# Slot numbers ahead of the z products, row transposes behind the next mixing, and a window of four dispatch scatters, in a fused two-layer kernel with a mixture of experts

## Chip, cores and metric

One core of a Trainium2 chip. The metric is the device time of the program in microseconds, as the median of several runs. The kernel is written by hand for each engine; engines meet only at semaphores.

## What is computed

2048 rows (64 sequences of 32) of width D = 256. Cut to what matters:

```python
# layer 0: a 32x32 mixing of the positions of each sequence (8 matrices to choose from), then a soft mixture
out = einsum('bct,bcd->bdt', x, w[subjects]) + b[subjects][:, :, None]
h = relu(out @ W1 + b1)
alpha = softmax(h @ W2 + b2)                        # 8 components
x1 = x + sum_k alpha_k * U_k (V_k out)              # rank 64 each
# layer 1: a 256x256 projection for each sequence (16 to choose from), then top 6 of 64 experts
c = x1 @ W[id] + b[id]
scores = softmax(c @ gate_w.T); w, idx = top_k(scores, 6); w = w / w.sum()
pos = rank of each (row, choice) within its expert, in row order; kept where pos < 384
y[row] += w * (silu(c @ w_gate[e].T) * (c @ w_up[e].T)) @ w_down[e].T     # 176 wide
result = x1 + y + (silu(c @ sh_gate.T) * (c @ sh_up.T)) @ sh_down.T       # shared part, 352 wide
```

## The kernel before, in words

**Groups.** Everything ahead of the experts runs in four groups (`g`) of 512 rows, four tiles of 128 rows each. The eight PSUM banks are given out by hand. Each engine has its own program for a group; the order in each is the order of the text.

- TensorE, `group(g)`: the mixture's logits (from `hT`), `vx(1)`, `vx(2)` (V times the mixed rows), four small transposes of `als`, `vx(3)`, the spreading of alpha (`spread_alpha`), the U products of `z` (L945), then eight transposes of `x1T` to rows (L954), the projections `cond(0)` to `cond(3)`, their transposes `condT`, the router's logits, and `mix(g+1)`: the next group's mixing, its W1 layer (L912) and `vx(0)`. Last the ranks of the group's choices (L1008), which wait for the choice mask `M`. In the last group `mix` gives way to the first two pieces of the shared part, `shared_chunk(0, 0)` and `(0, 1)`.
- VectorE, `group(g)`: softmax of the mixture, `als` (alpha in three bf16 parts), the four `z` products, the two `x1T` additions, then for g > 0 `slots_of_choices(g-1)` (L696 to L699: slot numbers `sli` of the group before), two copies to `ctok`, top 8 and its indices, `mixed(g+1)` (half of `h0T`), the six one-hot masks `OH` (f32), their sum `M` (one reduction), the running counts `mc`, the choices' weights (L771 to L778), and `sa`, `sc` out of the ranks. In the last group `shared_hidden` stands among these, and the slots of group 3 come last.
- ScalarE: exponentials, `alT`, the spread alphas, two copies of the transposed rows to `base`, two copies to `ctok`, one to `cTs`, the router's exponentials, then `hidden(g+1)`.
- GpSimd dispatches: for each group 24 indirect DMAs (L493, "scatters"), each writing 128 rows of 272 f32 from `ctok` to `slot_rows` in HBM at slots `sli`. It first waits until the group before has landed whole, then for `s_pair`, then issues the 24 without a wait between them. `ctok` and `sli` hold two groups.
- SyncE loads the projections for each sequence (`cw`, 16 of 256 KB in each group), then the weights of the first 12 experts, fills the unused slots (L407), waits for all dispatches, and loads each expert's rows back (L421).

**Shared part.** 12 pieces `shared_chunk(g, s)` (L1024: gate and up, 128 of 352 columns), and four `shared_down(g)` (L1036). Each `shared_add` puts 512 rows into `base`. The experts wait for the last of them (`s_sb`).

**Experts.** 64 steps. A step turns an expert's rows (`tokens`, L1059), does gate and up (L1091) at one of four widths (160, 224, 288, 384), and down for the expert before (L1115, L1116). ScalarE and VectorE scale the rows (L599, L854), and GpSimd adds them to `acc` in HBM (L510). At the end SyncE loads `acc` back, VectorE adds it to `base` (L882), and four stores finish.

Of the kernel before, what the change touches and what calls it, by code (L numbers as in the profile page):

```python
# [28 lines left out]
G = 4  # L29
# [21 lines left out]
UE = 4  # L51
NW = 12
# [10 lines left out]
def program(nc, x, xT, idq0, idb0, idb1, w0, fs0, W1, b1, W2, b2, VT, UT, cW, cb, gT, wblk, wdt, sgu, sd, out):  # L63
    ctx = ExitStack()
    with ctx:
# [125 lines left out]

        hh = sb("hh", [P, 2, 2, CAP])
# [12 lines left out]
        GUB = [4, 0, 2]  # L205
# [58 lines left out]
        s_scat = [sem(f"rows_dispatched{q}") for q in range(2)]  # L264
# [29 lines left out]
        def by_pieces(eng, used, work, done):  # L294
# [15 lines left out]
            with eng.Else():  # L310
                with eng.If(used > H):
                    work(0, P)
                with eng.Else():
                    work(0, H)
                eng.sem_inc(done or s_tick, 32)  # L315

# [36 lines left out]
        def _(sp):  # L353
# [59 lines left out]
            sp.wait_ge(s_cp, TG * G)  # L413
            for e in range(UE, NW):
                weights(sp, e, e)
            for q in range(2):
                sp.wait_ge(s_scat[q], 16 * TOPK * TG * G // 2)
# [31 lines left out]
        def _(pool):  # L449
# [81 lines left out]
        def _(act):  # L531
            act.sem_inc(s_ys, 1)

            def hidden(g):
                act.wait_ge(s_mix, 2 * g + 1)
                act.activation(h0T[:, 0, :], bank[0][:, :], ACT.Copy).then_inc(s_h0, 1)
                for c in range(DC):
# [3 lines left out]
            def group(g):  # L541
# [9 lines left out]
                for h in range(2):  # L551
                    act.wait_ge(s_x1p, 2 * g + h + 1)
                    act.activation(base[:, g * TG + 2 * h:g * TG + 2 * h + 2, :],
                                   bank[4 + h][:, :].rearrange("p (t d) -> p t d", d=D), ACT.Copy).then_inc(s_base, 1)
                if g >= 2:
                    act.wait_ge(s_scat[g % 2], (g // 2) * 16 * TOPK * TG)
# [4 lines left out]
                act.activation(cTs[:, g, :, 0:2 * P], bank[0][:, :].rearrange("p (k n) -> p k n", n=2 * P), ACT.Copy).then_inc(s_cTa, 1)  # L561
                act.wait_ge(s_m8, g + 1)
                act.activation(Lm[:, :, :], Lm[:, :, :], ACT.Exp).then_inc(s_m8e, 1)
                act.activation(v8m[:, :, :], v8m[:, :, :], ACT.Exp).then_inc(s_m8e, 1)
                if g < G - 1:
                    hidden(g + 1)

            hidden(0)
            for g in range(G):
                group(g)  # L570
            for g in range(G):
                for c, (lo, n) in enumerate(SCH):
# [3 lines left out]
                    act.activation(sil[0:n, c, :], bank[GUB[c]][0:n, :], ACT.Silu).then_inc(s_sil, 1)  # L576

# [31 lines left out]
        def _(dve):  # L609
# [78 lines left out]
            def shared_add(g):  # L688
                for h in range(2):
                    dve.wait_ge(s_sdp, 2 * g + h + 1)  # L690
                    rows2 = base[:, g * TG + 2 * h:g * TG + 2 * h + 2, :]
                    v.tensor_tensor(rows2, rows2, bank[7 - h][:, :].rearrange("p (t d) -> p t d", d=D), ALU.add).then_inc(s_sb, 1)

            def slots_of_choices(g):

                link(v.tensor_tensor(sc[:, :], sc[:, :], sa[:, :], ALU.add))  # L696
                link(v.tensor_tensor(OH[:, :, :], OH[:, :, :], sc[:, :].unsqueeze(1).to_broadcast([P, TOPK, TG * E]), ALU.mult))
                link(v.reduce_sum(slf[:, :, :], OH[:, :, :].rearrange("p k (t e) -> p k t e", e=E), AX.X))
                v.tensor_copy(sli[:, g % 2, :, :], slf[:, :, :]).then_inc(s_pair, 1)  # L699

            def group(g):
# [26 lines left out]
                if g:  # L728
                    slots_of_choices(g - 1)
                if g >= 2:  # L730
                    dve.wait_ge(s_scat[g % 2], (g // 2) * 16 * TOPK * TG)
# [13 lines left out]
                v.tensor_tensor(v8m[:, :, :], v8[:, :, :], v8[:, :, 0:1].to_broadcast([P, TG, 8]), ALU.subtract).then_inc(s_m8, 1)  # L745
                for t in range(TG):
# [444 lines left out]
```

## Time and profile before

| | us |
|---|---|
| median of 3 runs | 566.84 |
| lowest, highest | 562.27, 567.12 |
| profiled execution: its own time | 562.16 |
| profiled execution: span | 560.5 |

The busy shares of the span are PE 88%, weight load 65%, VectorE 54%, ScalarE 33%, GpSimd 53%. The mean granted TensorE clock was 0.973 of full speed. The span has three parts: the groups, to about 163 us; the shared part, to about 229 us; and the experts, from about 233 us, with the last scatters and the stores after 535 us. A busy share says nothing of which engine the others wait for; that is read from the idle time in front of single instructions.

### The profile page before, as it was taken

What the parts mean: (1) busy time and instruction counts of PE and PEld (TensorE: products, weight loads), DVE (VectorE), ACT (ScalarE), POOL (GpSimd) and SP (SyncE); (2) the same over time, 40 slices, a digit from 0 to 9 for tenths busy, and PEclk for the clock granted to TensorE, in tenths of its full rate; (3) what the DMA queues carried; (4) which work ended last, traced back from release to release, by engine and by line L of the source; (5) the groups of instructions that cost most, each with busy time, mean ns of one, the idle gap of its engine ahead of it and who ended that gap; (6) DMA issues with size and microseconds to landing.
All of it is one profiled execution on the core that took longest, in us unless ns stands there. A gap on an engine that the chain in (4) does not pass through costs nothing.

```text
span 560.5 us, 10609 instructions
## 1 busy us (share of the span) xinstructions
PE 495.3 (88%) x2505; PEld 362.4 (65%) x2505; DVE 303.9 (54%) x817; ACT 187.7 (33%) x398; POOL 298.8 (53%) x249
## 2 busy tenths in 40 slices
PE   1989998998998999689999999999999999999810
PEld 1535435454354555577888988898889788889710
DVE  6734757559278422254555655664656664556425
ACT  0122122211231101043444555554555454445400
POOL 4001007747647477214776775757746565677540
PEclk9999999998999999899999999999999999999975
DMA  6847938759532772267989999999899999865378
GB/s 181 269 153 284 335 96 291 246 183 318 198 141 99 243 286 109 95 185 206 210 212 246 235 227 252 243 251 226 203 267 253 244 215 229 205 113 91 37 179 305
DMA packets 88184, 117.17 MB, mean 209 GB/s; under 512 B 14464, under 2 KB 74288, under 8 KB 88112
## 3 DMA queue, kind: packets, MB, share of 16 engines
q1 hardware_dynamic: 55456, 57.05, 32.5%
q0 software_dynamic: 21840, 30.18, 25.4%
q10 hardware_dynamic: 10816, 28.97, 16.7%
q8 instruction: 47, 0.77, 0.5%
q14 instruction: 25, 0.20, 0.1%
HBM read 78.88 MB, written 39.16 MB: 211 GB/s over the span
## 4 chain that ended last, share of the span: by engine, by line
PE 69%; DVE 13%; issue 6%; DMA 4%; POOL 4%; ACT 1%; SPq 1%; POOLq 1%; DVEq 0%; ACTq 0%
PE bank L1091 27%; PE bank L1116 9%; PE bank L1115 9%; PE bank L1059 5%; PE bank L945 5%; POOL slot_rows L493 4%; PE bank L895 4%; PE bank L966 3%; DVE M L759 2%; DMA slot_rows<-ctok,sli 2%; DVE OH L754 1%; PE bank L980 1%; DMA cw<-acc 1%; DVE sil L652 1%; DMA acc<-OH,sids 1%
## 5 line engine op out<-in xcount | busy, mean ns | idle before, releaser
L493 POOL DMA_INDIRECT slot_rows<-ctok,sli x96 | 95.9, 999 | 85.1 <-DVE sli L699 51.4
L510 POOL DMA_INDIRECT acc<-sil,sids x64 | 97.6, 1525 | 65.9 <-ACT sil L599 31.8
L510 POOL DMA_INDIRECT acc<-OH,sids x63 | 96.1, 1525 | 53.1 <-issue 31.1
L859 DVE TENSOR_TENSOR hh<-sg,bank 48x384 f32<-48x384 f32 x64 | 35.6, 556 | 55.8 <-ACT sg L586 46.8
L599 ACT ACTIVATE sil<-bank,wcol 128x256 f32<-128x256 f32 x64 | 29.7, 474 | 52.3 <-PE bank L1116 51.1
L599 ACT ACTIVATE OH<-bank,wcol 128x256 f32<-128x256 f32 x64 | 29.8, 474 | 51.8 <-PE bank L1116 49.7
L1059 PE MATMUL bank<-ident,cw 128*128 128x128 f32 x276 | 41.6, 277 | 5.4 <-SPq L315 5.4
L1059 PEld LDWEIGHTS bank<-ident,cw 128*128 128x128 f32 x276 | 34.6, 143 | 12.3 <-issue 6.1
L584 ACT ACTIVATE sg<-bank 128x384 f32<-128x384 f32 x64 | 31.4, 491 | 32.1 <-PE bank L1091 30.4
L1024 PE MATMUL bank<-cTs,sgus 128*128 128x512 f32 (+1 forms) x96 | 42.1, 593 | 0.0
L861 DVE TENSOR_TENSOR hh<-sg,bank 128x384 f32<-128x384 f32 x64 | 35.5, 554 | 2.6
L586 ACT ACTIVATE sg<-bank 48x384 f32<-48x384 f32 x64 | 30.9, 484 | 16.5 <-PE bank L1091 15.8
L895 PE MATMUL bank<-h0T,VTs 128*128 128x512 f32 x64 | 31.9, 633 | 0.0
L854 DVE TENSOR_SCALAR OH<-bank,wcol 128x256 f32<-128x256 f32 x32 | 15.5, 483 | 28.9 <-PE bank L1116 25.7
L1024 PEld LDWEIGHTS bank<-cTs,sgus 128*128 128x128 f32 (+1 forms) x96 | 17.2, 181 | 21.6 <-issue 21.4
L945 PE MATMUL bank<-z,UTs 128*128 128x512 f32 x64 | 29.6, 605 | 1.6 <-DVE z L723 1.6
L854 DVE TENSOR_SCALAR sil<-bank,wcol 128x256 f32<-128x256 f32 x32 | 15.5, 484 | 28.4 <-PE bank L1116 28.1
L1091 PE MATMUL bank<-xgT,wb 128*128 128x160 f32 (+3 forms) x144 | 26.0, 333 | 2.5 <-issue 2.5
L1116 PE MATMUL bank<-wt,hh 128*128 128x256 f32 x92 | 27.4, 379 | 0.0
L1091 PEld LDWEIGHTS bank<-xgT,wb 128*128 128x128 f32 (+1 forms) x144 | 23.3, 196 | 3.9 <-issue 3.7
L576 ACT ACTIVATE sil<-bank 128x512 f32<-128x512 f32 (+1 forms) x12 | 7.2, 596 | 49.0 <-PE bank L1024 49.0
L723 DVE TENSOR_TENSOR z<-spread,bank 128x512 f32<-128x512 f32 x16 | 10.6, 685 | 23.7 <-ACT spread L550 23.7
(225 smaller groups left out, 946.4 us busy)
## 6 DMA issues: line engine op xcount, KB each, us to landing
cw<-in_cW SPq DMA_DIRECT2D x64, 256.0 KB, 3.7
cw<-slot_rows SPq DMA_DIRECT2D x94, 136.0 KB
wb<-in_wblk ACTq DMA_DIRECT2D x10, 496.0 KB
slot_rows<-blank SPq DMA_DIRECT2D x72, 68.0 KB, 3.4
acc<-zrow POOLq DMA_DIRECT2D x2, 2048.0 KB
cw<-acc SPq DMA_DIRECT2D x8, 512.0 KB, 6.0
bd<-in_wblk ACTq DMA_DIRECT2D x8, 496.0 KB
z<-in_wblk ACTq DMA_DIRECT2D x8, 496.0 KB
```

The costliest lines, as they stand in the source:

```text
L493: pool.indirect_dma_start(slots_d, bass.IndirectOffsetOnAxis(sli[:, g % 2, k, t:t + 1], 0), ctok[:, g % 2, t, :], None, bounds_check=SLOTS ...
L510: pool.indirect_dma_start(acc[u % 2], bass.IndirectOffsetOnAxis(sids[0:rows, u % SR, j:j + 1], 0), yo[u % UE][0:rows, j, :], None, bounds_ ...
L599: act.activation(yo[u % UE][:, j, :], bank[5 + j][:, 0:D], ACT.Copy, scale=wcol[:, u % SR, j:j + 1]).then_inc(s_ys, 1)
L859: v.tensor_tensor(hh[0:FT, u % 2, 1, :], sg[0:FT, 1, :], bank[4][CU:CU + FT, 0:CAP], ALU.mult).then_inc(s_hh, 1)
L861: v.tensor_tensor(hh[:, u % 2, 0, :], sg[:, 0, :], bank[3][:, 0:CAP], ALU.mult).then_inc(s_hh, 1)
L895: last = mm(bank[4 + o][:, :], VTs[:, c, o * P:(o + 1) * P], h0T[:, c, :], start=c == 0, stop=c == DC - 1)
L945: last = mm(bank[o][:, :], UTs[:, c, o * P:(o + 1) * P], z[:, c, :], start=c == 0, stop=c == KC - 1)
L1024: last = mm(bank[GUB[s_] + a][0:n, :], sgus[:, c, a, lo:lo + n], cTs[:, g, c, :], start=c == 0, stop=c == DC - 1)
L1059: return tr(bank[c][:, j * P:(j + 1) * P], xg[:, u % UE, j, c * P:(c + 1) * P], ident[:, :])
L1091: ins = mm(bank[o][0:m, 0:n], w(b, c), xgT[u % UE][:, c, 0:n], start=c == 0, stop=c == DC - 1)
L1115: mm(o, hh[:, u % 2, 0, j * P:(j + 1) * P], down_first(u % NW), start=True, stop=False)
L1116: return mm(o, hh[:, u % 2, 1, j * P:(j + 1) * P], wt[u % NW], start=False, stop=True)
```

## The change

- `slots_of_choices` is cut in two. `slots_begun` stands behind the last `als` copy, ahead of the z products; `slots_summed` behind the second z product. It used to stand behind the two `x1T` additions.
- The one-hot masks become bf16 (`OHb`, in the memory of `xgT2`), and `M` comes from three bf16 additions instead of one reduction.
- `mixed(g+1)` stands ahead of the index search on VectorE, and ahead of the router's exponentials on ScalarE.
- The eight row transposes (`base_rows`) move behind the mixing of the next group, or behind `shared_chunk(0, 1)` in the last group; `base` is copied later. `cond` takes tiles 0 and 1 together, the first half of `x1T` first.
- `vx(3)` is cut in two; its second half stands behind the first two `spread_alpha`.
- In the last group the slots come ahead of `shared_hidden(0, 1)`, `(0, 2)` and the choices' weights. GpSimd waits for both slots and weights.
- Dispatch: four semaphores in place of two. A scatter waits until the one four places ahead of it has landed; the wait for the whole group before is gone.
- `shared_down(3)`: its first tile moves to just ahead of the last expert's down, the other three behind it; its `shared_add` behind the last expert's rows. Banks are given out otherwise (`GUB`, `SDB`).
- SyncE's loads of expert weights 4 to 11 wait for the last row transposes, not for the last projections.

The core of the diff:

```diff
 # gpsimd
-                if g:
-                    pool.wait_ge(s_scat[(g - 1) % 2], ((g - 1) // 2 + 1) * 16 * TOPK * TG)
-                pool.wait_ge(s_pair, g + 1)
+                pool.wait_ge(s_pair, 2 * (g + 1))
                 for t in range(TG):
                     for k in range(TOPK):
+                        i = (g * TG + t) * TOPK + k
+                        if i >= DISP:
+                            pool.wait_ge(s_scat[i % DISP], 16 * (i // DISP))
                         pool.indirect_dma_start(slots_d, bass.IndirectOffsetOnAxis(sli[:, g % 2, k, t:t + 1], 0),
...
-                            .then_inc(s_scat[g % 2], 16)
+                            .then_inc(s_scat[i % DISP], 16)
 # scalar
                 act.activation(cTs[:, g, :, 0:2 * P], bank[0][:, :].rearrange("p (k n) -> p k n", n=2 * P), ACT.Copy).then_inc(s_cTa, 1)
+                if g < G - 1:
+                    mixed(g + 1)
                 act.wait_ge(s_m8, g + 1)
...
                 if g < G - 1:
+                    base_rows(g)
                     hidden(g + 1)
 # vector
+                if g:
+                    slots_begun()
                 for c in range(KC):
+                    if g and c == 2:
+                        slots_summed(g - 1)
                     dve.wait_ge(s_vx, KC * g + c + 1)
...
-                if g:
-                    slots_of_choices(g - 1)
...
-                    link(v.reduce_sum(M[:, :], OH[:, :, :].rearrange("p k n -> p n k"), AX.X))
+                    link(v.tensor_tensor(OHt[:, :, :], OHb[:, 0:3, :], OHb[:, 3:6, :], ALU.add))
+                    link(v.tensor_tensor(M[:, :], OHt[:, 0, :], OHt[:, 1, :], ALU.add))
+                    link(v.tensor_tensor(M[:, :], M[:, :], OHt[:, 2, :], ALU.add))
...
                 if last_group:
-                    slots_of_choices(g)
+                    slots_begun()
+                    slots_summed(g)
+                    shared_hidden(0, 1)
+                    shared_hidden(0, 2)
+                    choice_weights(g)
...
             rows_out(E - 1, E - 1)
+            shared_add(G - 1)
 # tensor
+            def base_rows(g):
+                for h in range(2):
+                    for c in range(DC):
+                        for t in (2 * h, 2 * h + 1):
+                            last = tr(bank[4 + h][:, (t % 2) * D + c * P:(t % 2) * D + (c + 1) * P], x1T[:, c, t * P:(t + 1) * P], ident[:, :])
+                    last.then_inc(s_x1p, 1)
...
-                vx(KC - 1)
+                vx_part(KC - 1, 0)
...
+                spread_alpha(0)
+                spread_alpha(1)
+                vx_part(KC - 1, 1).then_inc(s_vx, 1)
+                spread_alpha(2)
...
-                for c in range(DC):
-                    pe.wait_ge(s_x1, 2 * g + c + 1)
-                    for t in range(TG):
-                        last = tr(bank[4 + t // 2][:, (t % 2) * D + c * P:(t % 2) * D + (c + 1) * P], x1T[:, c, t * P:(t + 1) * P], ident[:, :])
...
-                pe.wait_ge(s_base, 2 * g + 2)
                 for t in range(TG):
                     router(t)
...
                     mix(g + 1)
+                    base_rows(g)
+                    layer1(g + 1)
                 else:
                     shared_chunk(0, 0)
                     shared_chunk(0, 1)
+                    base_rows(g)
...
-            pe.wait_ge(s_sb, 2 * G)
+            pe.wait_ge(s_hs, len(SCH) * G)
+            pe.wait_ge(s_sb, 2 * (G - 1))
             all_steps(step)
+            shared_down(G - 1, [0])
             down(E - 1, E - 1)
+            shared_down(G - 1, range(1, TG))
```

## Rows read from the trace of the kernel before

**Rows 1.** Time line of GpSimd: start, duration, instruction; in brackets idle before it, releaser

```profile
121.41 0.98 POOL L493 DMA_INDIRECT slot_rows<-ctok,sli  x1 [5.48 <-DVE sli L699]
...
159.38 0.98 POOL L493 DMA_INDIRECT slot_rows<-ctok,sli  x1 [7.19 <-DVE sli L699]
...
178.91 2.06 POOL L493 DMA_INDIRECT slot_rows<-ctok,sli  x1 [0.30 <-issue]
...
197.19 0.98 POOL L493 DMA_INDIRECT slot_rows<-ctok,sli  x1 [5.93 <-DMA slot_rows<-ctok,sli]
...
226.78 0.98 POOL L493 DMA_INDIRECT slot_rows<-ctok,sli  x1 [0.30 <-issue]
```

**Rows 2.** Chain that ended last, 188 to 200 us: start, length, what

```profile
190.27 6.13 DMA slot_rows<-ctok,sli
```

**Rows 3.** Scatters L493: landing times in us, from 120 to 155, then from 160 to 240

```profile
DMA to landing us min/median/max: 2.4/3.7/6.7
...
DMA to landing us min/median/max: 2.4/2.5/6.4
```

**Rows 4.** Time line of TensorE, start of the experts

```profile
233.22 1.09 PE L1059 MATMUL bank<-ident,cw 128*128 128x128 f32 x4 [4.01 <-SPq L315]
...
236.55 3.33 PE L1091 MATMUL bank<-xgT,wb 128*128 128x160 f32 x12
```

**Rows 5.** Stretches: length, busy us by engine (instructions), granted clock, DMA share, GB/s

```profile
229.00:240.00 11.00, 5.63 (x24) 4.88 (x24) 3.00 (x10) 1.96 (x4) 0.00 (x0) 0.69 0.30 88
...
300.00:400.00 100.00, 99.27 (x535) 88.55 (x534) 56.51 (x155) 50.33 (x111) 67.40 (x45) 1.00 0.95 235
```

**Rows 6.** Time line of TensorE, end of group 1 and group 2

```profile
88.84 0.38 PE L901 MATMUL bank<-bias,onesb 96*128 96x512 bf16 x1
...
92.55 3.70 PE L912 MATMUL bank<-h0T,W1s 128*128 128x512 f32 x8 [1.32 <-DVE h0T L621]
...
98.31 0.20 PE L1008 MATMUL bank<-M,tri 128*128 128x64 bf16 x1 [0.34 <-DVE mc L761]
...
104.27 1.98 PE L895 MATMUL bank<-h0T,VTs 128*128 128x512 f32 x4
...
108.05 1.98 PE L945 MATMUL bank<-z,UTs 128*128 128x512 f32 x4 [0.41 <-DVE z L723]
...
115.69 1.44 PE L954 MATMUL bank<-ident,x1T 128*128 128x128 f32 x8
116.97 0.27 PE L961 MATMUL bank<-cb,ohb 96*128 96x256 bf16 x1
```

**Rows 7.** Time line of VectorE, group 1 and group 2

```profile
94.53 2.81 DVE L759 TENSOR_REDUCE M<-OH 128x256 bf16<-128x1536 f32 x1
...
107.31 1.28 DVE L723 TENSOR_TENSOR z<-spread,bank 128x512 f32<-128x512 f32 x2 [3.71 <-ACT spread L550]
```

**Rows 8.** Time line of VectorE, last group

```profile
172.98 0.41 DVE L771 TENSOR_REDUCE zs<-Lm 128x4 f32<-128x256 f32 x1
...
174.58 0.18 DVE L778 TENSOR_TENSOR ctok<-v8m,s 128x24 f32<-128x24 f32 x1
...
178.35 1.76 DVE L697 TENSOR_TENSOR OH<-OH,sc 128x1536 f32<-128x1536 f32 x1
...
180.15 1.75 DVE L698 TENSOR_REDUCE slf<-OH 128x24 f32<-128x1536 f32 x1
```

**Rows 9.** Time line of TensorE, shared part

```profile
163.08 7.09 PE L1024 MATMUL bank<-cTs,sgus 128*128 128x512 f32 x16
...
172.19 7.09 PE L1024 MATMUL bank<-cTs,sgus 128*96 128x512 f32 x16
...
223.74 5.46 PE L1036 MATMUL bank<-sds,hs 128*128 128x256 f32 x24 [1.40 <-DVE hs L686]
```

**Rows 10.** Time line, last expert and first addition of `acc`

```profile
531.90 0.69 PE L1115 MATMUL bank<-hT,hh 128*128 128x256 f32 x2 [1.05 <-DVE OH L854]
...
542.81 1.22 DVE L882 TENSOR_TENSOR base<-base,cw 128x1024 f32<-128x1024 f32 x1 [7.43 <-DMA cw<-acc]
```

More of the change, by code:

```diff
@@ L263, in program @@
         s_pair = sem("slots_ready")
-        s_scat = [sem(f"rows_dispatched{q}") for q in range(2)]
+        s_scat = [sem(f"rows_dispatched{i}") for i in range(DISP)]
         s_v = sem("vector_chain")
@@ L315, in by_pieces, with dispatched @@
                 eng.sem_inc(done or s_tick, 32)
+        def dispatched(eng, g):
+            for i in range(DISP):
+                eng.wait_ge(s_scat[i], 16 * TOPK * TG // DISP * (g + 1))
         def notes(eng):
@@ L412, in _ @@
             sp.wait_ge(s_mix, DC * G)
[L413 removed]
+            sp.wait_ge(s_x1p, 2 * G)
             for e in range(UE, NW):
                 weights(sp, e, e)
[L416 to L417 removed]
+            dispatched(sp, G - 1)
             def loads(e, u):
@@ L532, in _, with mixed, hidden @@
             act.sem_inc(s_ys, 1)
-            def hidden(g):
+            def mixed(g):
                 act.wait_ge(s_mix, 2 * g + 1)
                 act.activation(h0T[:, 0, :], bank[0][:, :], ACT.Copy).then_inc(s_h0, 1)
+            def base_rows(g):
+                for h in range(2):
+                    act.wait_ge(s_x1p, 2 * g + h + 1)
+                    act.activation(base[:, g * TG + 2 * h:g * TG + 2 * h + 2, :],
+                                   bank[4 + h][:, :].rearrange("p (t d) -> p t d", d=D), ACT.Copy).then_inc(s_base, 1)
+            def hidden(g):
                 for c in range(DC):
@@ L550, in group @@
                     act.activation(spread[:, c % 2, :], bank[2 + c % 2][:, :], ACT.Copy).then_inc(s_spr, 1)
[L551 to L554, printed above, removed]
                 if g >= 2:
-                    act.wait_ge(s_scat[g % 2], (g // 2) * 16 * TOPK * TG)
+                    dispatched(act, g - 2)
                 for t in (0, 2):
@@ L745, in group @@
                 v.tensor_tensor(v8m[:, :, :], v8[:, :, :], v8[:, :, 0:1].to_broadcast([P, TG, 8]), ALU.subtract).then_inc(s_m8, 1)
+                if not last_group:
+                    mixed(g + 1)
                 for t in range(TG):
@@ L750, in group @@
                 link(v.tensor_copy(i8f[:, :, :], i8[:, :, :]))
-                if not last_group:
-                    mixed(g + 1)
                 for k in range(TOPK):
-                    last = v.tensor_tensor(OH[:, k, :].rearrange("p (t e) -> p t e", e=E),
+                    last = v.tensor_tensor(OHb[:, k, :].rearrange("p (t e) -> p t e", e=E),
                                            iota64[:, :].unsqueeze(1).to_broadcast([P, TG, E]),
@@ L890, in _, with vx_part @@
             pe.wait_ge(s_const, 4)
+            def vx_part(o, c):
+                return mm(bank[4 + o][:, :], VTs[:, c, o * P:(o + 1) * P], h0T[:, c, :], start=c == 0, stop=c == DC - 1)
             def vx(o):
-                for c in range(DC):
-                    last = mm(bank[4 + o][:, :], VTs[:, c, o * P:(o + 1) * P], h0T[:, c, :], start=c == 0, stop=c == DC - 1)
-                last.then_inc(s_vx, 1)
+                vx_part(o, 0)
+                vx_part(o, 1).then_inc(s_vx, 1)
             def mix(g):
@@ L1026, in shared_chunk, with shared_down @@
                 last.then_inc(s_sh, 1)
-            def shared_down(g):
-                pe.wait_ge(s_hs, len(SCH) * (g + 1))
-                for t in range(TG):
-                    if t % 2 == 0 and g:
+            def shared_down(g, tiles):
+                for t in tiles:
+                    if t == 0:
+                        pe.wait_ge(s_hs, len(SCH) * (g + 1))
+                    if t % 2 == 0 and 0 < g < G - 1:
                         pe.wait_ge(s_sb, 2 * (g - 1) + t // 2 + 1)
@@ L1045, in _ @@
             shared_chunk(1, 0)
-            shared_down(0)
+            shared_down(0, range(TG))
             for g in range(1, G):
@@ L1051, in _ @@
                     shared_chunk(g + 1, 0)
-                shared_down(g)
+                    shared_down(g, range(TG))
             get = notes(pe)
```

98 lines of the change are left out of this document (58 added, 40 removed).

## The prediction

> **What bounds the kernel now.** I read the stretches first. In the experts' part TensorE is busy 99.27 of 100 us at full clock [rows 5]: 64 steps whose cost is set by TensorE, so whatever brings the first step forward brings the end forward. The question is what sets the first step. The time line of TensorE shows it idle 4.01 us in front of the first expert's transposes, released by SyncE [rows 4]; the stretch from 229 to 240 us has it busy 5.63 of 11 us, at a mean granted clock of 0.69 [rows 5]. SyncE loads an expert's rows only when every scatter has landed. So I followed the scatters. Group 3's begin at 197.19 and the last begins at 226.78 [rows 1]: 23 steps of 1.286 us (0.98 of work, 0.30 between). From that last start to the first expert's transposes are 6.4 us (233.22 - 226.78). And 197.19 is late by itself: GpSimd sat idle 5.93 us for the landing of group 2's last scatter [rows 1], which took 6.13 us [rows 2], although VectorE's slots had been written by 182.3 (180.15 + 1.75 and a cast of 0.3) [rows 8]. Group 2's scatters in turn start at 159.38 after 7.19 idle us for slots [rows 1]. So a chain in series, slots of group 2, 24 scatters, landing, 24 scatters, landing, load, meets a second chain, TensorE's: groups, shared part to 229.2 (223.74 + 5.46) [rows 9]. The second ends only 4 us ahead of the first. Both must be shortened for a large gain, and the change touches both.
>
> **TensorE's chain, groups.** I measure a group from the start of its successor's mixing (88.84) to the U products (108.05) and on to the projections (116.97) [rows 6].
> - Row transposes: eight cost 1.28 us between 115.69 and 116.97. They leave the path to the projections in all four groups. They now stand between the next mixing and its W1 layer, where TensorE used to wait for `h0T` (1.32 us idle in front of L912 [rows 6]). With `mixed` ahead of the index search on VectorE, `h0T` is there about 3.1 us after the mixing began; mixing plus transposes take 2.27 + 1.28 = 3.55. L912 began at 3.7 before (92.55 - 88.84). So the transposes are hidden and 0.15 is left over. If that cover were gone they would cost 1.28 each again.
> - Ranks: they wait 0.34 us for VectorE [rows 6]. The mask sum costs 2.81 us [rows 7]. Three bf16 additions of 768, 256 and 256 elements replace it; no row shows one of that size in bf16. From above, by the f32 form (1.76 us for 1536 elements [rows 8], 0.41 for an operation of 256) they are 0.96 + 0.41 + 0.41 = 1.8 us; from below, three of the 0.18 us that the smallest operations cost [rows 8], 0.5. I take 1.8, the nearer in size. The index search (1.1 us) now stands behind `h0T`, which uses up what the sum saves. The mask is ready about when TensorE arrives: 0.4 us saved, with the 0.15 about 0.55.
> - `vx(3)` costs 1.98 us as the row has it, 1.9 from start to start [rows 6]; half of it moves off the way to the first spread: 0.95.
> - Slot numbers: `slots_begun` is 0.42 + 1.76 us, `slots_summed` 1.75 + 0.2 [rows 8]. The first goes into 3.71 us that VectorE sits idle ahead of the z products [rows 7], of which 2.7 remain when these start 0.95 earlier: hidden. The second delays the third z product to about 3.3 us after the first U product starts, and TensorE wants it after 4.0 (1.98 + 0.3 + 1.77): hidden, with 0.7 to spare. If the cover is gone, each costs up to 2.2 us a group.
>
> Sum: 4 x 1.28 for the projections, 3 x (0.55 + 0.95) = 4.5 for the passages between groups, and 0.9 for the first group's `vx(3)`: 10.5 us. The last group's router ends, and the shared part starts, at 163.08 - 10.5 = 152.6 [rows 9].
>
> **TensorE's chain, shared part.** Two pieces, the row transposes, ranks, and the wait for the late `base` copies give 9.0 us to the third piece, against 9.1 before (172.19 - 163.08) [rows 9]. From there to the end of the last piece nothing changes: 222.34 (223.74 less its 1.40 of waiting) becomes 211.8. The last `shared_down`, 5.46 us [rows 9], leaves for the tail. Then come two rounds of row transposes and the last piece's silu, product and copy: first gate matmul at about 214.6 against 236.55 [rows 4], 22 us earlier. And TensorE no longer comes from an idle stretch: the first step took 3.33 us for twelve matmuls at a mean clock of 0.69 in its stretch [rows 4, 5], where the same shape later takes 1.9. That gives 1.4 more: 23.4.
>
> **GpSimd's chain.** Slots are now written 2.6 us after the U products start, not 13.4 (121.41 - 108.05) [rows 1, 6]. For group 2 the dispatch moves from 159.38 by 10.8, and by the 9.2 us that the U products of group 3 come sooner: 139.4. Its 24 scatters need 30.9 us, to 170.3. Group 3 can follow at once if its slots and weights are there. By my sum over VectorE's last group, with the slots (4.1 us), two shared products (1.4) and the weights (172.98 to 174.76, 1.8 [rows 8]) in that order, they are ready 17.2 us after 152.6, at 169.8. Last scatter: 170.3 + 29.6 = 199.9; first expert's rows turned at 206.3 by the old 6.4 us. TensorE wants them at 211.8, so there are 5.5 us of slack.
>
> The new waits are what may eat it. Behind each stands every later scatter; for the last one waits SyncE's first load. An unmet wait costs landing plus 0.79 us (196.40 to 197.19) [rows 1, 2], so a scatter starts at the later of 1.286 after its predecessor and (landing + 0.79) after the one four ahead. With the median landing of 3.7 or 2.5 us [rows 3] that is 4.5 or 3.3 against 5.14: free. With 6.13 it is 6.92: 1.73 us a scatter. I expect that only while SyncE loads weights 4 to 11 beside group 3's dispatch, some 17 us: 3 to 4 scatters' worth, 4.4 us. A met wait I take at nothing; bounds are a slight gain (less queued, below nothing) and 0.1 us x 48 = 5 us, the spread between scatters of 0.98 and 1.1 us.
>
> One scatter took 2.06 us instead of 0.98 [rows 1]; it began at 178.91, inside the f32 mask product (178.35 to 180.11) [rows 8], the only such product that met the dispatch before. Now three of the four do, one of them within groups 2 and 3: 1.1 us, up to 2. The Trainium skill, "SBUF — State Buffer", "Who interferes with whom", states that a VectorE instruction with two SBUF inputs contends with GpSimd instructions that read SBUF, and infers that descriptor generation is not touched by it. By that inference the 1.1 us would be nothing; by "the other fully blocks" each product could hold a scatter for its whole 1.76 us.
>
> So 4.4 + 1.1 fills the 5.5 us: rows and TensorE arrive almost together. I take 1 us off the gain for it, and 1 for the start of the experts, where the rows of experts 1 to 3 still come one load at a time.
>
> **Tail.** The tile of `shared_down` ahead of the last down costs 1.34 us where TensorE waited 1.05 [rows 10]; 0.3 us late, which GpSimd's own chain of scatters (1.87 each, busy without a gap there) covers. The other three tiles (4 us) and VectorE's 1.4 us are over by about 541, ahead of the first `acc` at 542.81 [rows 10]: nothing.
>
> **Sum.** 562.16 (profiled execution) - 23.4 + 2 = 540.8. That execution lies at the lowest of the three runs (562.27), and their median is 4.7 us higher; I forecast 541 and let the range take in that level.
>
> **Rivals.**
> - *The window of four, or the lock, sets the experts' start.* For: landing reached 6.13 to 6.7 us when SyncE loads ran beside it [rows 2, 3]. If all of group 3 goes at 1.73 us, the last scatter starts at 210.1, rows are turned at 216.5 where TensorE wants them at 211.8, and TensorE's clock falls again (1.4): 562.2 - 23.4 + 4.7 + 1.4 + 2 = 547. Against: median 2.5 in the very stretch [rows 3].
> - *VectorE becomes the groups' bound.* The slots sit ahead of z with spare of 0.5 and 0.7 us. If the bf16 additions run slowly or the softmax chain starts late, up to 2.2 us in three groups return: 547 too, since GpSimd's chain also starts later.
> - *The window paces everything (slower).* Place: GpSimd, all 96 scatters. From a first start of 70.8 (its slots ride on group 1's U products) to the same rows at 233.22 the mean step may be (233.22 - 6.4 - 70.8) / 95 = 1.64 us; beyond that the change loses. 1.64 needs a mean landing of 5.8 us. At 6.13 it would give 1.73: +8 us, 570. Against: medians of 3.7 and 2.5.
> - *The change does little*: the experts are held by DMA after all (share 0.95 [rows 5]) and stretch by what they gained: 560. Against: TensorE 99% busy beside it, and a DMA share of 0.30 just before the experts [rows 5] leaves the prefetch complete in either case.
>
> **Chances.** Forecast 0.68, the first two rivals 0.25 together, the slower one 0.03, the last 0.04. Low end: if the additions cost 0.5, the window nothing and the experts' start is smooth, 23.4 becomes 28: 534. High end: 547 with the level of 4.7 above: 552. Faster by over 1% (about what a measurement of this kernel can tell) 0.93, within 1% 0.04, slower 0.03.
>
> **What would show it.** U products of group 2 near 101 us; third piece of the shared part near 161.6; GpSimd dispatching with hardly a gap from about 104 to 200; no idle stretch in front of the experts; first gate matmul near 214.6 at full clock; no mask reduction. It would be wrong if scatters step at over 1.4 us in groups 2 and 3, if z products wait for VectorE, or if experts' steps grow.

## The result, and the profile after

The changed kernel takes 546.81 us (median of 10, 543.98 to 550.47), against 563.33 (561.15 to 568.66) before on the same chips: a ratio of 0.9695, 95% interval 0.9657 to 0.9733. So it is 3% faster, 16.5 us. The forecast was 541, a gain of 21.4 us on the profiled execution before; 546.81 lies in the range (534 to 552), next to the 547 of the first two rivals. The profiled execution took 545.24 us with a span of 543.5, against 562.16 and 560.5.

TensorE's time line after, group 0 first, then the end of group 1 and group 2, which answer to [rows 6]:

```profile
31.37 0.39 PE L976 MATMUL bank<-identb,als 128*24 128x128 bf16 x4 [3.51 <-DVE als L753]
...
35.83 3.78 PE L993 MATMUL bank<-z,UTs 128*128 128x512 f32 x4
...
85.95 0.38 PE L936 MATMUL bank<-bias,onesb 96*128 96x512 bf16 x1
...
89.12 3.70 PE L956 MATMUL bank<-h0T,W1s 128*128 128x512 f32 x8
...
94.57 0.20 PE L1054 MATMUL bank<-M,tri 128*128 128x64 bf16 x1
...
103.49 1.99 PE L993 MATMUL bank<-z,UTs 128*128 128x512 f32 x4
...
110.98 0.38 PE L1003 MATMUL bank<-cb,ohb 96*128 96x256 bf16 x2
```

From the mixing to the U products are 17.54 us where there were 19.21, and from these to the projections 7.49 where there were 8.92. The brackets of idle time in front of L956 and L1054 are gone. Only group 0 is worse in this profile: TensorE idles 3.51 us for `als`, and its U products take 3.78 us where the same ones take 1.99 in group 2; the granted clock from 34 to 40 us is 0.50, its lower level of 1.2 GHz. That is not the change's doing alone. Experiment 9 below has the same program up to there, and its profile shows:

```profile
17.29 5.58 PE L956 MATMUL bank<-h0T,W1s 128*128 128x512 f32 x8 [0.88 <-DVE h0T L642]
...
31.41 0.39 PE L976 MATMUL bank<-identb,als 128*24 128x128 bf16 x4 [1.60 <-DVE als L753]
...
34.69 1.98 PE L993 MATMUL bank<-z,UTs 128*128 128x512 f32 x4
```

`als` comes at the same time (31.4), but the W1 layer took 5.58 us where the changed kernel's profile has 3.67 (both at a granted clock of 1.00), so TensorE idled less, and the clock stayed at 1.00. From there on experiment 9 is 3 us ahead: its third piece of the shared part starts at 157.13, not 160.42. The kernel before has both forms too, 5.53 and 1.65 us in its own profile, 3.67 and 3.51 in experiment 3. What decides between them stays open. Two traces that differ in this can't be compared to within 3 us; experiments 1, 2, 4 and 10 have the first form, 5, 6, 7, 9, 11 and 12 the second (W1 5.3 to 5.8 us).

VectorE after, the masks of group 1 and the z products of group 2, against [rows 7]:

```profile
92.35 0.56 DVE L795 TENSOR_TENSOR xgT<-xgT 128x768 bf16<-128x768 bf16 x1
92.94 0.33 DVE L796 TENSOR_TENSOR M<-xgT 128x256 bf16<-128x256 bf16 x1
...
102.74 1.28 DVE L761 TENSOR_TENSOR z<-spread,bank 128x512 f32<-128x512 f32 x2 [0.99 <-ACT spread L569]
103.94 1.75 DVE L720 TENSOR_REDUCE slf<-OH 128x24 f32<-128x1536 f32 x1
```

The z products still wait for ScalarE (0.99 us), not for the slot numbers. The mask sum is 0.56, 0.33 and 0.29 us in place of 2.81.

The start of the shared part and of the experts, against [rows 9] and [rows 4]:

```profile
151.67 7.08 PE L1072 MATMUL bank<-cTs,sgus 128*128 128x512 f32 x16
...
160.42 7.11 PE L1072 MATMUL bank<-cTs,sgus 128*96 128x512 f32 x16 [0.53 <-ACT base L552]
...
215.99 1.09 PE L1109 MATMUL bank<-ident,cw 128*128 128x128 f32 x4 [5.40 <-SPq L321]
...
219.53 3.57 PE L1141 MATMUL bank<-xgT,wb 128*128 128x160 f32 x12
```

The first gate matmul is at 219.53 against 236.55: 17.0 us, the whole difference of the spans. TensorE is done at 210.6 and idles 5.40 us for rows; at this point its clock has fallen again (3.57 us for the first step, granted clock 0.50 from 219.5 to 223). So the dispatch set the experts' start. GpSimd after, against [rows 1]:

```profile
142.17 0.98 POOL L504 DMA_INDIRECT slot_rows<-ctok,sli  x1 [2.66 <-DMA slot_rows<-ctok,sli]
...
161.74 2.05 POOL L504 DMA_INDIRECT slot_rows<-ctok,sli  x1 [0.30 <-DMA slot_rows<-ctok,sli]
...
182.41 0.98 POOL L504 DMA_INDIRECT slot_rows<-ctok,sli  x1 [1.48 <-DMA slot_rows<-ctok,sli]
...
209.54 0.98 POOL L504 DMA_INDIRECT slot_rows<-ctok,sli  x1 [0.30 <-issue]
```

The brackets over 0.30 that name a DMA are scatters that waited for the landing of the one four ahead. The chain that ended last has a landing of 7.15 us ahead of group 2's first scatter, and in group 3 two of 6.70 and 6.31 us, where expert weights are loaded beside (SyncE issues these loads from 174.6 to 183.2):

```profile
134.17 7.15 DMA slot_rows<-ctok,sli
...
176.95 6.70 DMA slot_rows<-ctok,sli
...
184.44 6.31 DMA slot_rows<-ctok,sli
```

### The profile page after: what moved, and what is told of

Same layout as the page of the kernel before. It is cut to its first block, busy times and chain, and to the rows that moved or that the text cites. A ratio compares the mean times of both kernels' runs of the same rounds, so it can differ in the third digit from the quotient of the medians.

```text
span 543.5 us, 10616 instructions
## 1 busy us (share of the span) xinstructions
PE 492.5 (91%) x2505; PEld 363.1 (67%) x2505; DVE 296.8 (55%) x825; ACT 187.1 (34%) x398; POOL 300.1 (55%) x249
## 4 chain that ended last, share of the span: by engine, by line
PE 61%; DMA 22%; issue 7%; DVE 5%; POOL 3%; POOLq 1%; SPq 1%; ACT 0%; DVEq 0%; ACTq 0%
PE bank L1141 28%; DMA slot_rows<-ctok,sli 19%; PE bank L1166 10%; PE bank L1165 10%; PE bank L1109 6%; POOL slot_rows L504 3%; PE bank L927 2%; PE bank L993 2%; DVE sil L673 1%; DMA cw<-acc 1%; DMA acc<-OH,sids 1%; PE bank L939 1%; PE bank L1010 1%; PE bank L956 1%; DVE bias L680 0%
## 5 line engine op out<-in xcount | busy, mean ns | idle before, releaser
L504 POOL DMA_INDIRECT slot_rows<-ctok,sli x96 | 97.3, 1014 | 64.1 <-DMA slot_rows<-ctok,sli 26.3
L605 ACT ACTIVATE sg<-bank 128x384 f32<-128x384 f32 x64 | 31.4, 490 | 34.2 <-PE bank L1141 32.8
L607 ACT ACTIVATE sg<-bank 48x384 f32<-48x384 f32 x64 | 30.9, 482 | 15.4 <-PE bank L1141 14.4
L1072 PEld LDWEIGHTS bank<-cTs,sgus 128*128 128x128 f32 (+1 forms) x96 | 17.2, 181 | 22.2 <-issue 21.4
L993 PE MATMUL bank<-z,UTs 128*128 128x512 f32 x64 | 31.4, 636 | 0.0
L1085 PE MATMUL bank<-sds,hs 128*128 128x256 f32 (+1 forms) x96 | 21.6, 379 | 0.0
```

The costliest lines, as they stand in the source:

```text
L993: last = mm(bank[o][:, :], UTs[:, c, o * P:(o + 1) * P], z[:, c, :], start=c == 0, stop=c == KC - 1)
L1072: last = mm(bank[GUB[s_] + a][0:n, :], sgus[:, c, a, lo:lo + n], cTs[:, g, c, :], start=c == 0, stop=c == DC - 1)
```

## The experiments

Twelve kernels. Ratios are to the kernel before on the same chip, with 95% intervals; 1 us is about 0.0018 of the ratio. The intervals reach 1.4 to 3 us to either side, so differences between two experiments under some 3 us are not measured. "The window of eight" is the first of them, and the base of seven others.

**1. A window of eight.**

```diff
-DISP = 4
+DISP = 8
```

> The changed kernel with a window of eight scatters in place of four (DISP = 8, eight semaphores). Theory A (the unmet waits of the window of four hold the dispatch back, and the dispatch sets the experts' start): no scatter waits for a landing any more, the last scatter starts at 201 to 203 us instead of 209.5, TensorE's idle time of 5.4 us ahead of the first expert's transposes is gone, and the time falls by 4 to 6 us to about 541. Theory B (the transfers themselves are what is slow, the wait only shows it): scatters are issued earlier but land no earlier, the experts start where they do now, within 1 us of the changed kernel.

541.17 us, ratio 0.9587 (0.9541 to 0.9633), against 0.9695 for the changed kernel: about 6 us faster. Last scatter and first rows:

```profile
201.26 0.98 POOL L504 DMA_INDIRECT slot_rows<-ctok,sli  x1 [0.30 <-issue]
```

```profile
210.26 0.60 PE L1109 MATMUL bank<-ident,cw 128*128 128x128 f32 x4
...
212.91 0.63 PE L1109 MATMUL bank<-ident,cw 128*128 128x128 f32 x4 [2.05 <-DVE xgT L864]
...
213.74 3.45 PE L1141 MATMUL bank<-xgT,wb 128*128 128x160 f32 x12 [0.20 <-issue]
```

No idle time in front of the first transposes, and the first gate matmul at 213.74, where the prediction had put it at 214.6. Theory A holds: the waits cost the time, not the transfers. Both traces have the same form of group 0 (third piece of the shared part at 160.26 and 160.42), so they compare cleanly.

**2. The changed kernel with the old group waits** (two semaphores, wait for the whole group before).

```diff
+                if g:
+                    pool.wait_ge(s_scat[(g - 1) % 2], ((g - 1) // 2 + 1) * 16 * TOPK * TG)
                 pool.wait_ge(s_pair, 2 * (g + 1))
...
-                        if i >= DISP:
-                            pool.wait_ge(s_scat[i % DISP], 16 * (i // DISP))
```

> The changed kernel with the dispatch waits of before: two semaphores, and each group's first scatter waits for the whole group before; no wait inside a group. Theory A: each boundary between groups costs one landing plus 0.8 us (3 to 5 us), but the stalls inside the groups go; by sum, group 3's first scatter starts at 176 and its last at 206, against 209.5: 2 to 4 us faster than the changed kernel. A rival (the window is what made the change pay): the boundaries cost more than the stalls, last scatter at 213 or later, 3 us or more slower than the changed kernel.

548.74 us, ratio 0.9701 (0.9647 to 0.9755): no difference from the changed kernel that can be measured, so neither forecast held. The boundaries cost 3.14, 3.77 and 5.75 us; by my sum group 3 would begin at 176, and it began at 182.14, since the last landing of group 2 was again a long one (5.75 us idle, 5.93 in the kernel before).

```profile
182.14 0.98 POOL L504 DMA_INDIRECT slot_rows<-ctok,sli  x1 [5.75 <-DMA slot_rows<-ctok,sli]
...
211.71 0.98 POOL L504 DMA_INDIRECT slot_rows<-ctok,sli  x1 [0.30 <-issue]
```

So a window of four gave back about as much inside the groups as it saved between them.

**3. The kernel before with the window of four alone.** The diff is the dispatch part of the change.

> The kernel before with the window of four alone (four semaphores, no wait for the whole group). Theory A: the 5.9 us boundary ahead of group 3's scatters goes, but the loads of expert weights now run beside waiting scatters, which costs 4 to 5 us; last scatter at about 225.5 instead of 226.8: 0 to 2 us faster than before. Rival: the boundary was pure loss, the last scatter starts at 221, and the experts follow TensorE's end at 229: 4 to 5 us faster.

565.90 us, ratio 1.0025 (0.9983 to 1.0067): nothing. Group 3's scatters begin at 191.54 in place of 197.19, and end at 224.99 in place of 226.78 [rows 1]: 33.5 us for 23 steps, 3.9 over the 29.6 of an unhindered row. That is theory A's price. The first gate matmul comes at 234.84 for 236.55, 1.7 us earlier, but nothing of it shows in the time; by the interval at most 1 us was gained.

**4. The changed kernel with the last `shared_down` ahead of the experts.**

```diff
+            pe.wait_ge(s_sb, 2 * G)
             all_steps(step)
-            shared_down(G - 1, [0])
             down(E - 1, E - 1)
-            shared_down(G - 1, range(1, TG))
```

> The changed kernel with the last shared_down back ahead of the experts (TensorE 5.4 us more work there, nothing in the tail). Theory A (rows come last in the changed kernel): the work falls into TensorE's idle 5.4 us, the time stays within 1.5 us of the changed kernel, and the first expert's matmuls may even run at the higher clock. Rival (TensorE's end sets the start): 4 to 5.5 us slower.

548.04 us, ratio 0.9683 (0.9628 to 0.9738), the changed kernel's own. TensorE still waits for SyncE's rows, 1.25 us in place of 5.40. So moving 5.4 us of TensorE's work out of the way was worth nothing that can be measured as long as rows came last.

**5. The same on the window of eight.**

> The changed kernel with the window of eight and the last shared_down back ahead of the experts. Theory A (with the window of eight TensorE's own chain sets the experts' start, its idle time there is 0): the 5.4 us are now paid in full, 4.5 to 5.5 us slower than the window of eight alone, so about 546. Rival (the tail hides nothing, or rows still come last): less than 2 us slower.

544.25 us, 0.9647 (0.9615 to 0.9678): 3.4 us slower than the window of eight, less than the 4.5 to 5.5 expected, and the two intervals overlap. The traces differ in group 0 (third piece of the shared part at 157.27 and 160.26), so I count from that piece: to the first gate matmul it is 59.83 us against 53.48, 6.35 more, and of that the first step gives 1.55 back (1.90 us instead of 3.45, after an idle time of 1.48 us instead of 2.05). That is 4.8 us, as expected.

```profile
216.22 0.63 PE L1107 MATMUL bank<-ident,cw 128*128 128x128 f32 x4 [1.48 <-DVE xgT L863]
217.10 1.90 PE L1139 MATMUL bank<-xgT,wb 128*128 128x160 f32 x12 [0.25 <-issue]
```

**6. The row transposes back ahead of the projections, window of eight.**

```diff
+                for c in range(DC):
+                    pe.wait_ge(s_x1, 2 * g + c + 1)
+                    for t in range(TG):
+                        last = tr(bank[4 + t // 2][:, (t % 2) * D + c * P:(t % 2) * D + (c + 1) * P], x1T[:, c, t * P:(t + 1) * P], ident[:, :])
...
                     mix(g + 1)
-                    base_rows(g)
```

> The window of eight with the row transposes back ahead of the projections in all four groups, and the copies to base back behind the spreads. By the prediction's term (1.28 us a group, hidden behind the mixing after the change) the groups end 4 to 5 us later and, with TensorE's chain setting the start, the time is 4 to 5.5 us above the window of eight alone, 545 to 546.5. Rival (the transposes only swapped one wait for another): under 2 us.

The loads of expert weights 4 to 11 wait for the projections again, and `base` is copied early again.

545.00 us, 0.9645 (0.9618 to 0.9673): 3.3 us slower than the window of eight, a little under the forecast of 4 to 5.5; the two intervals overlap. The shared part starts at 154.33, against 148.52 in experiment 5, whose groups are those of the window of eight with the same form of group 0: 5.8 us. There the third piece starts 7.5 us after the first instead of 8.75, so 1.2 us come back, which the expectation had not counted: 4.6 us are left.

**7. The slot numbers back behind the `x1T` additions, window of eight.**

```diff
-                if g:
-                    slots_begun()
                 for c in range(KC):
-                    if g and c == 2:
-                        slots_summed(g - 1)
...
+                if g:
+                    slots_begun()
+                    slots_summed(g - 1)
```

> The window of eight with the slot numbers of the group before back behind the two x1T additions. TensorE's chain keeps its times (the z products lose a delay that was hidden). Theory A: groups 0 to 2 dispatch about 10 us later, group 2 from 150 and group 3 behind it without a gap, last scatter at 211 to 213, rows turned at 218 to 219 against 210.3 that TensorE wants: 6 to 9 us slower than the window of eight alone, about 548. Rival (the dispatch has slack whatever the slots' place): within 2 us.

553.94 us, 0.9798 (0.9760 to 0.9836): 12 us slower, more than the 6 to 9 expected, and the trace shows a second mechanism. ScalarE waited in group 2:

```profile
ACT ctok L574 <- DMA slot_rows<-ctok,sli: 11.6, 1, 11.6
```

`ctok` holds two groups. Group 2 may write it only when group 0 has been dispatched (last scatter at 110.90 here). TensorE then waits 4.03 us for `ctok`, so the groups themselves stop: the U products of group 3 begin at 142.28, against 133.20 in experiment 5, which has the same form of group 0. Rows then come last too (5.00 us idle at 224.05).

**8. VectorE's set-up behind group 0's softmax, window of eight.**

```diff
-            biases(BG, B)
...
                 if g:
                     slots_begun()
+                else:
+                    later_setup()
...
+                if g == 0:
+                    biases(BG, B)
                 dve.wait_ge(s_xT, 16 * g + 16)
```

`later_setup` makes `ohb` and `cb3`.

> The window of eight, with three pieces of VectorE's set-up (the second half of the first layer's biases, the one-hot masks and bf16 parts for the projections' bias; 5 us) moved from ahead of group 0's softmax to behind its als copy and behind its z products. In the changed kernel TensorE idles 3.51 us for group 0's als and then works at half clock (z products' matmuls 3.78 us instead of 1.98). Theory C (both are VectorE's set-up standing in the way): the idle time falls under 0.5 us, the clock holds, group 0 ends 5 to 7 us earlier and the whole kernel is 5 to 7 us faster than the window of eight alone, about 535. Rival (the clock drop comes anyway, by what ran before): only the idle time comes back, 2.5 to 3.5 us.

535.91 us, 0.9483 (0.9459 to 0.9508): 5.9 us faster than the window of eight, and the intervals lie apart. The idle time and the slow matmuls are both gone:

```profile
27.95 0.39 PE L979 MATMUL bank<-identb,als 128*24 128x128 bf16 x4
31.23 1.98 PE L996 MATMUL bank<-z,UTs 128*128 128x512 f32 x4
```

The third piece of the shared part starts at 153.78: 6.5 us ahead of the window of eight's profile, 3.5 ahead of experiment 5, where group 0 had kept its clock. So how much of the 5.9 us is the idle time and how much the clock depends on how often each form of group 0 comes, which was not measured.

**9. The changed kernel with weights 4 to 11 loaded behind the dispatch.**

```diff
+            dispatched(sp, G - 1)
             for e in range(UE, NW):
                 weights(sp, e, e)
-            dispatched(sp, G - 1)
```

> The changed kernel (window of four), with SyncE's loads of expert weights 4 to 11 behind the wait for all dispatches instead of ahead of it. Asks who makes the landings of 6 to 7 us. Theory D (these loads do): with nothing beside them, group 3's scatters land in 2.5 us, no scatter waits for a landing, and the last starts 29.6 us after the first of group 3, at about 205.3 instead of 209.5. The rows' loads then queue behind sixteen weight loads, so that the experts start some 8 us later; the time is not what is asked. Rival (the fills, or scatters' own writes): stalls stay.

A single run, 551.93 us. Group 3's scatters start at 173.66 and end at 203.23, 29.57 us, with every step at 1.29. Rows then come behind the weights, as expected: first gate matmul at 225.01. Landing times of group 3 here, then in the changed kernel:

```profile
DMA to landing us min/median/max: 2.4/2.5/4.1
```

```profile
DMA to landing us min/median/max: 2.4/2.5/6.7
```

Theory D holds in this run: without the weight loads the long landings of group 3 are gone. The fills stood where they did, so the rival does not explain them; the long landings of the groups before were not tested.

**10. What on VectorE holds a scatter back.** Operations that nothing reads, beside the dispatch, on the window of eight.

```diff
                     shared_hidden(g, c)
+                    if g == 2 and c == 0:
+                        link(v.tensor_tensor(OH[:, :, :], OH[:, :, :], OH[:, :, :], ALU.min))
+                    if g == 2 and c == 1:
+                        link(v.tensor_scalar(OH[:, :, :], OH[:, :, :], 1.0, None, ALU.mult))
+                        link(v.tensor_copy(OH[:, 0:3, :], OH[:, 3:6, :]))
+                    if g == 2 and c == 2:
+                        link(v.tensor_tensor(OH[:, :, :], OH[:, :, :], OH[:, :, :], ALU.min))
+                        link(v.tensor_tensor(OH[:, :, :], OH[:, :, :], OH[:, :, :], ALU.min))
```

> The window of eight, with seven idle pieces of VectorE in the shared part filled by operations that nothing reads, on the 128x1536 f32 one-hot tensor beside the dispatch: an f32 minimum of two SBUF inputs (behind shared product (2,0)), an f32 scale and an f32 copy of half the size with one SBUF input (behind (2,1)), and two more two-input minima (behind (2,2)). Theory P1 (two SBUF inputs hold scatters back, as the one scatter of 2.05 us beside the mask product suggests): scatters beside each minimum take 1.5 to 2.1 us, those beside the scale and the copy 0.98 to 1.1. Theory P2 (one-input operations in the fast two-port mode hold them back): the other way round. Theory P3 (chance): none.

A single run, 541.65 us. The expectation's "seven idle pieces" is wrong: it is five operations in three places. VectorE's side, then GpSimd's (every scatter from 170 us on that took over 1.0 us):

```profile
188.97 1.75 DVE L860 TENSOR_TENSOR OH<-OH 128x1536 f32<-128x1536 f32 x1
...
192.51 1.14 DVE L862 TENSOR_SCALAR OH<-OH 128x1536 f32<-128x1536 f32 x1
193.68 0.56 DVE L863 COPY OH<-OH 128x768 f32<-128x768 f32 x1
...
195.94 1.75 DVE L865 TENSOR_TENSOR OH<-OH 128x1536 f32<-128x1536 f32 x1
197.72 1.76 DVE L866 TENSOR_TENSOR OH<-OH 128x1536 f32<-128x1536 f32 x1
```

```profile
189.32 2.26 POOL L504 DMA_INDIRECT slot_rows<-ctok,sli  x1 [0.30 <-DMA slot_rows<-ctok,sli]
...
193.17 1.32 POOL L504 DMA_INDIRECT slot_rows<-ctok,sli  x1 [0.30 <-issue]
...
196.08 2.46 POOL L504 DMA_INDIRECT slot_rows<-ctok,sli  x1 [0.30 <-issue]
...
198.84 1.49 POOL L504 DMA_INDIRECT slot_rows<-ctok,sli  x1 [0.30 <-issue]
```

P1 holds for the minima: the scatter that began inside each took 0.5 to 1.5 us more. But the scatter that began inside the one-input scale took 0.34 more as well, so P1's "0.98 to 1.1" for it was wrong, and P2 has a part. One rule fits all four: a scatter that begins inside such an operation is held about to its end. From the scatter's start to the end of the operation are 1.40, 0.48, 1.61 and 0.64 us; the scatters took 1.28, 0.34, 1.48 and 0.51 more than 0.98. The scatter at 191.88, which had begun before the scale, took 0.98. The kernel's own mask products do the same: in the window of eight they start at 99.84, 132.90 and 161.02, and the scatters that began inside them, at 101.02, 133.61 and 161.37, took 1.43, 1.90 and 2.26 us (0.45, 0.92 and 1.28 more, with 0.58, 1.05 and 1.41 to the product's end). The last scatter starts at 204.49, 3.2 us later than in the window of eight.

**11. VectorE's copy of the first turned rows ahead of the last shared product**, on experiment 8.

```diff
             tokens(0, 0)
+            shared_hidden(G - 1, 2)
             slots(0, 0)
```

> The window of eight and the later set-up, and VectorE's copy of the first expert's turned rows ahead of the last shared product (before, TensorE idled 2.05 us between the first two experts' transposes for that copy, and its clock fell in the first step: 3.47 us for twelve matmuls instead of 1.9). Expected: the idle time falls to about 1.1 us, first gate matmul 1 to 1.5 us earlier, and where the clock holds 1.5 more: 1 to 3 us faster than the window of eight with later set-up, about 534. Rival: the product is now last and gives the time back, no difference.

532.21 us (531.46 to 535.96), 0.9383 (0.9341 to 0.9425): faster than experiment 8, whose interval it does not touch, by 3.7 us in the medians and 5.6 in the ratio; the forecast was 1 to 3. The first step keeps the clock:

```profile
207.29 0.63 PE L1113 MATMUL bank<-ident,cw 128*128 128x128 f32 x4 [1.34 <-DVE xgT L867]
208.12 1.90 PE L1145 MATMUL bank<-xgT,wb 128*128 128x160 f32 x12 [0.20 <-issue]
```

The step and the idle time in front of it account for about 2.3 us (1.57 and 0.71); the rest I can't place, also because each profile shows one execution: this one had 5.36 us for W1 in group 0 where experiment 8 had 3.70, and its third piece starts 1.57 us later. This is the fastest version: 6% under the kernel before.

**12. The mask sum by one reduction again, window of eight.**

```diff
-                    link(v.tensor_tensor(OHt[:, :, :], OHb[:, 0:3, :], OHb[:, 3:6, :], ALU.add))
-                    link(v.tensor_tensor(M[:, :], OHt[:, 0, :], OHt[:, 1, :], ALU.add))
-                    link(v.tensor_tensor(M[:, :], M[:, :], OHt[:, 2, :], ALU.add))
+                    link(v.reduce_sum(M[:, :], OHb[:, :, :].rearrange("p k n -> p n k"), AX.X))
```

> The window of eight, with the mask sum by one reduction of the six bf16 masks again in place of the three bf16 additions (1.14 us in the trace). If the reduction takes 2.8 us as it did on f32, the mask is ready 1.7 us later, TensorE waits about 1.4 us for it in three groups, and the softmax that follows is late too: 3 to 5 us slower than the window of eight alone, about 545. Rival (the mask had slack in the new order): under 1.5 us slower. The reduction reads bf16 and may be faster than on f32.

547.90 us, 0.9679 (0.9627 to 0.9730): 5.2 us slower than the window of eight. Group 1, VectorE and TensorE:

```profile
94.11 2.78 DVE L795 TENSOR_REDUCE M<-xgT 128x256 bf16<-128x1536 bf16 x1
```

```profile
97.85 0.20 PE L1052 MATMUL bank<-M,tri 128*128 128x64 bf16 x1 [1.52 <-DVE mc L797]
...
100.54 6.38 PE L925 MATMUL bank<-h0T,VTs 128*128 128x512 f32 x8
```

The wait is the 1.5 us that I expected; in groups 0 to 3 it is 1.52, 1.52, 1.63 and 1.01 us, 5.7 in all. Behind it eight matmuls take 6.38 us (granted clock 0.58), where the same eight take 3.68 at full clock: 2.7 us more than the wait itself. But this execution is the slowest of the six, at 554.33 us and a mean clock of 0.960. Four of the six took 546.5 to 548.3 us at 0.971 to 0.973, as high as the window of eight's own (0.970 to 0.976). So the 5.2 us are about the waits alone, and the fall of the clock came on top in this execution, not in most.

## Why the prediction was right, and what it mis-sized

- **The bound before** (two chains that end nearly together): right. Experiment 3 shortens neither chain by much and gains nothing; experiments 4 and 5, the same edit with and without the dispatch in the way, gave nothing and 3.4 us (4.8 by the traces).
- **TensorE's chain, groups**: 10.5 us forecast, 11.4 measured (163.08 - 151.67), but that closeness is partly luck. The profile before had run eight matmuls of group 3 at a mean granted clock of 0.68 (5.38 us for 3.68), and the profile after lost 1.8 us in group 0. In experiment 9, the same program, the shared part starts at 148.38, 14.7 us earlier than before; the U products of group 2 begin at 103.49 in one and 100.27 in the other, to either side of the 101 of the forecast. The transposes are hidden as said: putting them back cost 3.3 us by the ratio and 4.6 by the traces (experiment 6). The bf16 additions cost 1.2 us, not my 1.8. The mask in time, for which I had put down 0.4 us, is worth 5.2 us in experiment 12: in the new order TensorE comes to it so early that the old reduction would make it wait 1.0 to 1.6 us in each group. One thing I did not see: in group 0 `als` comes no sooner than before (31.4 us), so TensorE can idle there up to 3.5 us.
- **TensorE's chain, shared part and tail**: right. Third piece at 160.4 with a base of 151.7, 8.75 us (9.0 forecast). TensorE free at 210.6 (211.8). The tail cost nothing: from the first gate matmul to the end it is 324.0 us, against 323.9 before; `shared_add` ended at 522.4, ahead of the first addition of `acc` at 526.91.
- **GpSimd's chain**: the step that failed. The prediction put the unhindered last scatter at 199.9, or 201.0 with the 1.1 us for the lock (one scatter held beside the mask product); the window of eight, where no wait for a landing holds a scatter back, has it at 201.26, with one scatter held 1.3 us, and group 2's first at 139.40, the very number. With the window of four I added 4.4 us for group 3, to 205.4. It was 209.54. Group 3's part was right (35.2 us from group 2's last scatter to its own last, against 30.9 unhindered: 4.3). Missing were the stalls before: group 2 began at 142.17 instead of 139.4, behind a landing of 7.15 us, issued at 134.17 as SyncE issued the last loads of the projections and the first of expert weights (cause not tested there), and took 2.6 us too long, 1.1 of them the lock. I had taken the waits as free by the median of 3.7 us, where the landings above some 4.4 us (5.14 less 0.79) are what they cost. So rows and TensorE did not arrive together: TensorE was done at 210.6, the first rows came at 215.99.
- **The lock**: the sum's 1.1 us for one scatter beside the mask product was measured at 1.07 (161.74). The Trainium skill, "SBUF — State Buffer", "Who interferes with whom", infers that two-input tensor operations leave descriptor generation alone. Experiment 10 speaks against that inference: scatters of 2.26, 2.46 and 1.49 us beside them, against 0.98. No scatter was held for a whole product of 1.76 us, only for what was left of it.
- **The sum**: 540.8 for the profiled execution, which took 545.24. The first gate matmul came 4.9 us after my 214.6, and the 1.4 us of the clock were not gained; less the 2 us that I had taken off, that is 4.3 of the 4.4 us. The clock's term failed with the window of eight as well (3.45 us for the step): TensorE idled 2.05 us between the first two experts' transposes, for a copy that VectorE made only behind the last shared product. Experiment 11 moved the copy, and the step took 1.90.
- **What that makes of the forecast**: the time lies in the range because the range was drawn to hold the rival "the window sets the experts' start" (547), and what happened is that rival: rows last by 5.4 us, the clock down. Its own place for the cost, all scatters of group 3 at 1.73 us, was not right either; half of it arose ahead of group 3. With the window at eight the forecast's own mechanism holds, and the time is 541.17; that it is so near 541 is partly luck, with groups that ended 1.3 us sooner than forecast (160.26 for 161.6) against a first step at the lower clock.

## What to carry to other kernels

A window of outstanding DMAs is sized by the long landings, not by the median: landing plus wake-up (0.8 us here) of the slowest must fit into window times issue step (7.15 + 0.8 against 4 x 1.286 = 5.1, or 8 x 1.286 = 10.3). Where two chains meet, an edit to the one that is ahead is worth nothing until the other is shortened; test it with and without. A wait of TensorE can cost more than itself: some waits of 1.5 to 3.5 us here were followed by matmuls that took 1.5 to 3 us longer, others were not. And before two traces are compared for what an edit did, compare the part that the edit leaves alone: here group 0 alone differed by 3 us between executions of one program.

## What the runs showed of the hardware

- A scatter that began inside a two-input operation of VectorE with an f32 result of 1536 elements took longer than its 0.98 us by what was left of that operation, less 0.12 to 0.13 us: six times in experiment 10 and the window of eight, 0.45 to 1.48 us. Inside a one-input f32 scale of 1.14 us it was much the same, 0.34 us with 0.48 left (seen once). The reduction over the same tensor (162.97 to 164.7 in the changed kernel) left the scatter at 164.10 at 0.98.
- After idle times of 3.51 us (group 0 of the changed kernel), 1.52 us (experiment 12) and 2.05 us (window of eight, first step) matmuls ran at a granted clock of 0.5 to 0.6 for a while: 3.78 us for 1.98, 6.38 for 3.68, 3.45 for 1.90. After 1.34 and 1.48 us (experiments 11 and 5), 1.60 us (experiment 9, group 0) and 3.51 us (experiment 3, group 0) the next ones did not. In the kernel before, eight matmuls of group 3 took 5.38 for 3.68 us, at a mean granted clock of 0.68, after only 0.35 us of idle time, the eight small matmuls of the ranks and the mixture's logits. So the length of the idle time alone does not decide it.
- A one-reduction sum over six masks took 2.78 us in bf16 and 2.81 in f32; bf16 additions of 768 elements took 0.56.
